# A mixture of experts whose second layer is split by output features instead of by experts, with the last steps of an eight-core kernel rearranged

**Profile.** One profiled execution on the slowest core, in us unless ns is written; L12 is line 12 of the kernel. 1 busy time (PEld: TensorE's weight loads), 2 busy tenths in 40 slices (PEclk: granted clock), 3 DMA queues, 4 the chain that ended last, 5 costly groups with the idle time before them and its releaser, 6 DMA issues.

```text
span 184.1 us, 3664 instructions; the slowest of 8 cores (183.2 to 184.2 us)
## 1 busy us (share of the span) xinstructions
PE 176.2 (96%) x1464; PEld 132.2 (72%) x1464; DVE 121.6 (66%) x336; ACT 93.1 (51%) x144; POOL 40.0 (22%) x45
## 2 busy tenths in 40 slices
PE   7999999999999999999999999999999898999993
PEld 7588785586877898988979778888788653235661
DVE  0487887699989988848924295965685567874102
ACT  2583666198857677864743246434988401012120
POOL 0007988568820440000500020010000001000000
PEclk9999999999999999999999999999999999999999
DMA  5999999400000794999639998078344495000000
GB/s 145 212 286 328 308 351 232 123 2 5 0 0 0 166 232 111 284 207 304 233 64 207 286 251 293 24 151 182 97 142 117 120 266 153 0 4 0 0 0 12
DMA packets 16715, 27.15 MB, mean 147 GB/s; under 512 B 849, under 2 KB 11979, under 8 KB 16316
## 3 DMA queue, kind: packets, MB, share of 16 engines
q1 hardware_dynamic: 16266, 26.62, 53.0%
q10 hardware_dynamic: 434, 0.32, 1.0%
HBM read 26.88 MB, written 0.06 MB: 146 GB/s over the span
## 4 chain that ended last, share of the span: by engine, by line
PE 70%; DVE 14%; ACT 8%; issue 4%; DMA 2%; POOL 0%; DVEq 0%; ACTq 0%
PE psum L807 10%; PE psum L704 10%; PE psum L1082 6%; PE psum L820 5%; PE psum L754 4%; PE psum L988 4%; PE psum L1057 4%; PE psum L884 3%; PE psum L768 3%; PE psum L898 3%; PE psum L1002 3%; DMA w_raw<-in_w_kv 2%; PE psum L837 2%; PE psum L727 2%; PE psum L716 2%
## 5 line engine op out<-in xcount | busy, mean ns | idle before, releaser
L807 PE MATMUL psum<-probsT,v 125*128 125x224 f32 x96 | 22.7, 363 | 0.1
L459 POOL TENSOR_TENSOR k_r<-k_var,minus_half 125x4 f32<-125x4 f32 x12 | 14.1, 1173 | 19.5 <-DVE k_var L1179 19.4
L807 PEld LDWEIGHTS psum<-probsT,v 125*128 125x128 f32 x96 | 16.3, 190 | 1.7 <-issue 0.9
L754 PE MATMUL psum<-kT_hi_lo,qT_hi 128*112 128x500 f32 x48 | 17.0, 405 | 0.2 <-DVE s_max L1223 0.2
L583 ACT COPY probsT<-psum 125x448 f32<-125x448 f32 x17 | 9.0, 531 | 15.6 <-PE psum L820 15.5
L704 PE MATMUL psum<-w_hi,ctx_hi 128*125 128x512 f32 x40 | 16.7, 417 | 0.0
L1223 DVE CUSTOM_DVE_ANT_0 probs<-psum,mask 112x500 f32<-112x500 f32 x24 | 15.8, 674 | 1.4 <-issue 1.4
L704 PE MATMUL psum<-w_lo,ctx_hi 128*125 128x512 f32 x40 | 15.8, 395 | 0.0
L704 PE MATMUL psum<-w_hi,ctx_lo 128*125 128x512 f32 x40 | 15.8, 394 | 0.0
L659 ACT ACTIVATE p<-psum,m_exp_bias,m_exp_scale 125x896 f32<-125x896 f32 (+1 forms) x13 | 13.2, 1042 | 2.9 <-PE psum L988 2.9
L820 PEld LDWEIGHTS psum<-ident,probs 112*125 112x125 f32 x96 | 13.9, 189 | 0.5
(11 more groups left out here) (238 smaller groups left out, 388.1 us busy)
## 6 DMA issues: line engine op xcount, KB each, us to landing
e_w<-in_e_w SPq DMA_DIRECT2D x10, 512.0 KB, 5.1
e_w<-in_e_w SPq DMA_DIRECT2D x6, 768.0 KB, 12.2
wq<-in_L_Wq SPq DMA_DIRECT2D x1, 2048.0 KB, 15.3
wo<-in_L_Wo SPq DMA_DIRECT2D x4, 512.0 KB, 7.8
e_b<-in_e_b SPq DMA_DIRECT2D x2, 748.0 KB, 8.1
e_w<-in_e_w SPq DMA_DIRECT2D x2, 640.0 KB, 13.0
ctx_raw<-in_ctxT SPq DMA_DIRECT2D x5, 250.0 KB, 9.2
w_raw<-in_w_kv SPq DMA_DIRECT2D x4, 256.0 KB, 6.5
```

The source lines that it names most:

```text
L459: pool.tensor_tensor(r, kvar[:, c % SLOTS, :], mhalf[:CH, 0:NKV], ALU.pow).then_inc(kr_ready, 1)
L754: mm = pe.matmul(ps[m % 3][:TT, 0:SB], qq[:, 2 * u:2 * u + 2, :].rearrange("p h s -> p (h s)"), kT[:, u // 2, part, n * SB:(n + 1) * SB], ...
L807: mm = pe.matmul(ps[6 + gk % 2][:, 0:QG], V[:CH, c, gk * HD:(gk + 1) * HD], pT[:, r % 2, cc, :], start=c == 0, stop=c == NC - 1)
```

**Old kernel.**

| what | value |
|---|---|
| time, median of 3 runs | 185.99 us (185.97 to 186.02) |
| the profiled execution's own time | 186.2 us |
| its span, slowest core | 184.2 us (cores 183.2 to 184.2) |
| PE (TensorE matmul) busy | 176.2 us, 96% |
| DVE (VectorE) busy | 121.6 us, 66% |
| ACT (ScalarE) busy | 93.1 us, 51% |
| granted TensorE clock, mean of the core | 0.997 |

**Task.**

```python
x = x + tanh(g_xattn[1]) * L1_xattn(layernorm(x), ctx, ...)   # softmax attention, @ Wo + bo, scaled, layernorm(delta)
# L1_ffn on y = layernorm(x); 32 routed experts (top 6), 2 shared ones, 256 -> 176 -> 256
logits = y @ router_w + router_b
gates = top-6 of softmax(logits), renormalised, else 0
ffn = sum_e gates[e] * (relu(y @ w1[e] + b1[e]) @ w2[e] + b2[e])
x = x + tanh(g_ffn[1]) * ffn
```

**Modification.**

- The experts' second layer (`outputs`): each partition half now holds one half of the features for all experts, so a matmul has 128 moving columns in place of 256, and there are twice as many. The bias product with the gates is split in the same way.
- One VectorE step (128x128) takes the place of the two residual steps (64x256) at the end. The residual before the experts is kept in that layout (`x_halves`) and also takes one step in place of three. Two DMAs, from SyncE and ScalarE, store the halves.
- The transposes of the hidden values use three PSUM banks in place of two, and groups of them stand next to each other.
- The gates are transposed after the third block of the first layer, not after the second.
- The last chunk's scores are issued right behind those of the chunk before, ahead of value product 8.
- The scaled attention output `o1T` is written in two steps, and the projection waits for each of them.

```diff
-H_BANKS = (0, 1, 2, 6)
+H_BANKS, HT_BANKS = (0, 1, 2, 6), (3, 5, 7)
...
-            sp.wait_ge(x_ready, 2)
-            sp.dma_start(out, x[:S, :]).then_inc(stored, 16)
-            sp.wait_ge(stored, 16)
+            sp.wait_ge(x_ready, 1)
+            sp.dma_start(out[:, 0:P], x_halves[:S, :]).then_inc(stored, 16)
+            sp.wait_ge(stored, 32)
...
+            act.wait_ge(x_ready, 1)
+            act.dma_start(out[:, P:H], x_halves[TP:TP + S, :]).then_inc(stored, 16)
...
             for c in range(NC):
-                if c + 2 < NC:
+                if c < NC - 3:
                     scores1(c + 2)
+                if c == NC - 4:
+                    scores1(NC - 1)
                 values1_product(c)
...
-            pe.wait_ge(oc_ready, 1)
             pe.wait_ge(oc_set, 1)
-            delta([o1[:, j, :] for j in range(H1 // HR)], lambda c, cols: wo1[:, c, cols], False, True).then_inc(wo1_done, 1)
+            for j in range(H1 // HR):
+                pe.wait_ge(oc_ready, 1 + j // 2)
+                mm = delta([o1[:, j, :]], lambda c, cols: wo1[:, j, cols], False, j == H1 // HR - 1)
+            mm.then_inc(wo1_done, 1)
...
             def hidden_to_columns(n):
                 pe.wait_ge(h_ready, experts_for(groups[n]))
-                if n >= 2:
-                    pe.wait_ge(ht_copied, n - 1)
+                if n >= len(HT_BANKS):
+                    pe.wait_ge(ht_copied, n - len(HT_BANKS) + 1)
...
             def outputs(n):
...
-                    for k in range(2):
-                        second = w2[:, i, k, :] if i < NT - 1 else w2t[:TAIL, k, :]
-                        mm = pe.matmul(ps[4][k * TP:(k + 1) * TP, 0:H], hT[:w, i, k * TP:(k + 1) * TP], second,
-                                       start=i == 0 and k == 1, stop=i == NT - 1)
+                    for e in range(2):
+                        second = w2[:, i, e, :] if i < NT - 1 else w2t[:TAIL, e, :]
+                        for k in range(2):
+                            mm = pe.matmul(ps[4][k * TP:(k + 1) * TP, 0:P], hT[:w, i, e * TP:(e + 1) * TP],
+                                           second[:, k * P:(k + 1) * P], start=False, stop=i == NT - 1 and e == 1)
...
-            for b in range(2):
+            for b in range(3):
                 hidden(b)
-
             pe.wait_ge(g_ready, 1)
             pe.transpose(ps[7][:NE, 0:TP], g[:TP, :], ident[:TP, :TP]).then_inc(gt_done, 1)
-            hidden(2)
+            hidden(3)
             pe.wait_ge(gt_copied, 1)
-            pe.matmul(ps[4][:TP, 0:H], gT[:, :], b2[:NE, :], start=True, stop=False)
-            hidden(3)
+            for k in range(2):
+                pe.matmul(ps[4][k * TP:(k + 1) * TP, 0:P], gT[:, :], b2[:NE, k * P:(k + 1) * P], start=True, stop=False)
+            hidden(4)
             hidden_to_columns(0)
-            hidden(4)
             hidden_to_columns(1)
+            hidden(5)
             outputs(0)
-            hidden(5)
-            for n in range(2, len(groups)):
-                hidden_to_columns(n)
-                outputs(n - 1)
-            outputs(len(groups) - 1).then_inc(y_done, 1)
+            hidden_to_columns(2)
+            hidden_to_columns(3)
+            outputs(1)
+            outputs(2)
+            hidden_to_columns(4)
+            hidden_to_columns(5)
+            for n in range(3, len(groups)):
+                mm = outputs(n)
+            mm.then_inc(y_done, 1)
...
-            dve.scalar_tensor_tensor(out=o1[:, :, 0:S], in0=heads.rearrange("p (j s) -> p j s", s=S),
-                                     scalar=1.0 / (1.0 + 1e-8), in1=o1_sum[:, :].rearrange("p (j s) -> p j s", s=S),
-                                     op0=ALU.mult, op1=ALU.mult).then_inc(oc_ready, 1)
+            for js in (slice(0, 2), slice(2, 4)):
+                dve.scalar_tensor_tensor(out=o1[:, js, 0:S], in0=heads.rearrange("p (j s) -> p j s", s=S)[:, js],
+                                         scalar=1.0 / (1.0 + 1e-8), in1=o1_sum[:, :].rearrange("p (j s) -> p j s", s=S)[:, js],
+                                         op0=ALU.mult, op1=ALU.mult).then_inc(oc_ready, 1)
...
-            for k in range(2):
-                ins = dve.tensor_scalar(x[:, k * P:(k + 1) * P], d[k * TP:(k + 1) * TP, :], rstd3[k * TP:(k + 1) * TP, 0:1], None,
-                                        ALU.mult)
-            ch.link(ins)
-            ch.link(dve.tensor_tensor(x[:, :], x[:, :], x_beta[:, :], ALU.add))
+            dve.scalar_tensor_tensor(out=x_halves[:, :], in0=d[:, :], scalar=rstd3[:, 0:1], in1=x_halves[:, :],
+                                     op0=ALU.mult, op1=ALU.add)
...
             dve.wait_ge(y_done, 1)
-            residual(4, lambda k: gate[k * TP:(k + 1) * TP, 3:4], x_ready)
+            dve.scalar_tensor_tensor(out=x_halves[:, :], in0=ps[4][:, 0:P], scalar=gate[:, 3:4], in1=x_halves[:, :],
+                                     op0=ALU.mult, op1=ALU.add).then_inc(x_ready, 1)
```

More of the change, by code:

```diff
@@ L262, in flamingo_program @@
         rs, rs2 = (sb(n, [P, 1]) for n in ("rs", "rs_squared"))
+        x_halves = sb("x_halves", [P, P])
         st2, mv2 = sb("split_stats", [P, 12]), sb("split_mv", [P, 2])
@@ L673, in _ @@
                 whole = min(i1, NT - 1)
-                ins = act.copy(hT[:, i0:whole, :], ps[3 + 2 * (n % 2)][:, 0:(whole - i0) * P].rearrange("p (i s) -> p i s", s=P))
+                bank = ps[HT_BANKS[n % len(HT_BANKS)]]
+                ins = act.copy(hT[:, i0:whole, :], bank[:, 0:(whole - i0) * P].rearrange("p (i s) -> p i s", s=P))
                 if i1 == NT:
-                    ins = act.copy(hT[:TAIL, NT - 1, :], ps[3 + 2 * (n % 2)][:TAIL, (whole - i0) * P:(whole - i0 + 1) * P])
+                    ins = act.copy(hT[:TAIL, NT - 1, :], bank[:TAIL, (whole - i0) * P:(whole - i0 + 1) * P])
                 ins.then_inc(ht_copied, 1)
+            act.wait_ge(x_ready, 1)
+            act.dma_start(out[:, P:H], x_halves[TP:TP + S, :]).then_inc(stored, 16)
         @block.tensor
@@ L1067, in hidden_to_columns @@
                     w = min(HE, (i + 1) * P) - i * P
-                    mm = pe.transpose(ps[3 + 2 * (n % 2)][:w, (i - i0) * P:(i - i0 + 1) * P], h[:, i * P:i * P + w], ident[:, :])
+                    mm = pe.transpose(ps[HT_BANKS[n % len(HT_BANKS)]][:w, (i - i0) * P:(i - i0 + 1) * P], h[:, i * P:i * P + w], ident[:, :])
                 mm.then_inc(ht_done, 1)
@@ L1281, in _, with residual @@
             outputs_out(NKV - 1)
-            def residual(bank, scalar_of, sem_=None):
+            def residual(bank, scalar_of):
                 for k in range(2):
@@ L1288, in residual @@
                                                    scalar=scalar_of(k), in1=x[:, :], op0=ALU.mult, op1=ALU.add)
-                    if sem_ is None or k == 0:
-                        ch.link(ins)
-                    else:
-                        ins.then_inc(sem_, 2)
+                    ch.link(ins)
             def act_scales(n, rows, factor):
@@ L1406, in beside_attention @@
                         dve.tensor_scalar(xc[k * TP:(k + 1) * TP, :], x_beta[:, k * P:(k + 1) * P], mv[:, 0:1], None, ALU.subtract)
+                        dve.tensor_copy(x_halves[k * TP:(k + 1) * TP, :], x_beta[:, k * P:(k + 1) * P])
             dve.wait_ge(k1_lo_ready, 2 * NSB - 1)
```

**Effect.** Change in run time: -1.2%.

The changed kernel takes 183.86 us (median of 4 runs, 183.78 to 183.90) against 185.98 us (185.91 to 186.02) for the kernel before in the same comparison: 2.12 us less, ratio 0.9878 with a 95% interval of 0.9864 to 0.9893, which is 1.99 to 2.53 us.

A forecast was written before the change was run, and what follows sets the result against it. Bounds in turn: TensorE against ScalarE in the last attention, VectorE for normalisations and router, then TensorE until the last VectorE step and store. Terms -0.15 -0.35 -0.2 -0.7 +0.5 = -0.9 us gave 185.1 us, range 184.4 to 186.0.

The forecast's parts named there:

- Merged transposes I count as zero: TensorE's last stage: grouping the transposes of the hidden values next to each other was forecast to gain 0 us.
- The price of narrower matmuls: Experts' second layer: twice as many matmuls of 128 columns in place of 256 were taken to cost 0.5 us.
- the worst case: Second layer: each narrow pair costs the projection's 0.136 us, adding 1.8 us; with stores ending 0.2 us later, 186.6 us.
- The wide figure: Second layer before: 16 matmuls of 256 columns in 1.88 us, a pair 0.235 us, half a wide pair 0.1175 us.
- last scores issued sooner gain nothing: Last attention: the exponential also overwrites product 8's buffer; product 8 now follows the scores, so both finish as before.
- projection starts sooner with its input in two steps: Projection: its 0.46 us wait is ended by o1T; written in two steps, it starts about 0.15 us sooner.
- wait for the gates goes: Ahead of the gates' transpose: TensorE's 0.35 us idle time goes with a third expert block ahead of it.
- bias product on both column halves: Gates' bias product: 0.64 us on one column half; on both it should lose 0.2 us.
- one residual step in place of two: End of kernel: two steps of 484 ns become one like the 351 ns one; with the gap, 0.7 us saved.
- two stores in place of one: End of kernel: storing the halves by two DMAs was counted as zero.

**Why the prediction had the direction right and the size wrong.**

The forecast was 185.1 us with a range of 184.4 to 186.0; the kernel takes 183.86 us, 2.12 us under the kernel before, where 0.9 us had been forecast. Two steps failed, and with them more than half of the gain was left out.

**"Merged transposes I count as zero" is the step that failed, the larger of the two.** The merge is the largest single gain. TensorE's last stage goes back and forth between matmuls that use 64 columns of the array (first and second layer of the experts) and transposes that use all 128. Each such change costs 0.15 to 0.18 us beyond the columns that are streamed, and the new order has 6 of them in place of 12. With only the old order of TensorE's last stage put back into the changed kernel, the stretch from the first expert matmul to the residual step took 26.03 us in place of 25.29 us: 0.74 us. The price was also measured by itself: eight extra matmuls on all 128 columns, put between the matmuls of the second layer, cost 0.35 us more each than eight pairs of 64-column matmuls with as many columns, for two changes of shape each.

The Trainium skill, TensorEngine Tiling, section Key Properties, states that changing the tiling mode drains TensorE. The runs agree that such a change has a price: 0.35 us there and back. In the trace of the kernel after, the weight loads between the transposes and the second layer pause for 0.17 to 0.20 us at each change, where within either group they follow without a break. What the engine does in that pause no run here shows.

**The price of narrower matmuls was set too high, at 0.5 us with up to 1.8 us as the worst case.** It was taken from the projection, 8 f32 matmuls of 128 columns in 1.02 to 1.09 us, or 0.127 us and more each; in so short a group the start-up is a large part, as the first 16 matmuls of the narrow second layer take 1.75 us, 0.109 us each. The wide figure that it was set against was too high as well: 8 wide matmuls took 1.88 us behind transposes, and 1.73 us in the new order, where the first of them follow a first-layer block. With the second layer put back to 256 columns in the new order it took 10.83 us, against 10.96 us with 128 columns: the narrow shape costs 0.13 us over 96 matmuls. From the two traces alone it even looked like a gain, 11.29 us down to 10.96 us, because the saved changes of shape fall into the same lines; in the old order the narrow layer took 11.42 us.

**The other terms, by what was measured:**

| step of the prediction | forecast | measured |
|---|---|---|
| last scores issued sooner gain nothing | 0 | -0.10 us |
| projection starts sooner with its input in two steps | -0.15 us | -0.23 us |
| wait for the gates goes (first layer and gates' transpose together) | -0.35 us | -0.42 us |
| bias product on both column halves | -0.2 us | -0.21 us |
| one residual step in place of two | -0.7 us | -0.72 us |
| two stores in place of one | 0 | +0.1 us or less |
| merged transposes, changes of shape | 0 | -0.94 us |
| narrow second layer | +0.5 us | +0.13 us |

The row on the changes of shape is what is left of the two traces: 0.48 us less for the transposes and 0.33 us less for the second layer, plus the 0.13 us that the narrow shape costs. With the old order alone put back it is 0.74 us, because that run differs by five changes and not by six: in the kernel after, the first-layer block behind the gates' bias product pays for a change too, as the bias product uses 34 rows of the array and the block 128. Either way a change comes to 0.15 to 0.16 us.

On the last scores the wait that was forecast is the one found; a gain of 0.10 us was left out. Their exponential now waits for the value product of chunk 8 and not for the scores, as the timeline of ScalarE in the kernel after says (start us, us, what, idle before):

```profile
143.84 1.34 ACT L660 ACTIVATE p<-psum,m_exp_bias,m_exp_scale 125x448 f32<-125x448 f32 x2 [0.16 <-PE psum L1006]
```

From the first scores of the second attention to this exponential it took 16.40 us before and 16.30 us after. In both orders two scores and one product have to be done first. The 0.10 us fits the price of a change of shape, as scores and products differ in shape too: the last two groups of scores take 1.50 us in a row, where with a product between them they took 0.84 and 0.86 us, and about half of that is lost again behind the product. This is read from the two traces and was not tried by itself.

On the gates the reason was only half of it. The wait of 0.35 us was said to go because a third block of the first layer stands ahead of their transpose. With the transpose put back behind the second block, the stretch grew by only 0.15 us; the other 0.2 us had gone because three VectorE steps ahead of the logits became one, which brings the gates 0.28 us sooner. The steps themselves became 0.7 us shorter (1.03 us to 0.34 us), but the logits then wait 0.45 us for a GpSimd step.

The terms add up to 2.4 us, more than the measured 2.12 us but within its interval (1.99 to 2.53 us). In the traced pair, the slowest core entered the second attention 0.32 us later after than before; over the cores that moment varies by about 1 us in both traces (126.28 to 127.22 us before, 126.41 to 127.54 us after), and the change alters no step ahead of it. Averaged over the 8 cores the moment is 126.98 us before and 126.89 us after, and the mean span fell from 183.9 to 181.4 us, by 2.5 us. So in this pair the terms account for what the cores gained, and the slowest core, by which the time goes, shows about 0.4 us less of it.

**What to carry to other kernels.**

Where TensorE sets the time, count how often neighbouring matmuls change between parts of the array and all of it, and put those of one shape next to each other; one more PSUM bank was enough here to do so, and 5 to 6 changes fewer were worth 0.7 to 0.9 us of 186 us. Take the price of a narrower matmul from the slope between a short and a long run of them, not from one short group with its start-up in it. A final reduction over partition halves can be moved into the accumulation for almost nothing: 0.13 us of matmul time saved 0.72 us of VectorE time at the end, where nothing overlaps it.

**What the runs showed of the hardware that was not expected.**

A change from 64 columns to 128 and back costs 0.35 us in f32 (granted clock 1.00 in that stretch), and it lengthens both sides: the full matmul from 0.22 to 0.42 us and the four 64-column matmuls behind it from 0.44 to 0.59 us. A change in the rows alone is paid for as well: a first-layer block takes 1.87 us behind the bias product on 34 rows and 1.71 us behind another block. Halving the moving width from 256 to 128 columns in pairs of 64-column matmuls costs about 1% (10.96 against 10.83 us), though the weights are then loaded twice as often (184 loads against 92 in the tiles of 128 rows). A 128x128 f32 transpose streams in about 0.11 us (four more of them cost 0.43 us), half of what a pair of 64-column f32 matmuls with as many moving columns takes (0.22 us).
